# Attention and routed experts on one core: a third buffer of attention terms, a new order of work in every turn, and the last weight blocks quantised earlier

### What does this kernel compute?

```python
x = x + attention(layernorm(x), ctx, ctx, Wq, bq, Wk, bk, Wv, bv, Wo, bo)   # 16 heads, softmax within a sequence
h = layernorm(x) * gamma + beta
def bit_quant(W):
    scale = clip(mean(abs(W), axis=-1), 1e-5)
    return clip(round(W / scale), -1, 1) * scale
shared = silu(h @ bit_quant(shared_w1).T) @ bit_quant(shared_w2).T
probs = softmax(h @ router_w.T)                # 8 experts
e, gate = argmax(probs), max(probs)            # one expert per token
x = x + shared + gate * (silu(h @ bit_quant(expert_w1[e]).T) @ bit_quant(expert_w2[e]).T)
```

### What was edited?

Terms get a third slot in DRAM and a third buffer in SBUF, and the stores of queries and of keys get semaphores of their own per slot. The store of chunk c+3 now waits for the load of chunk c, and the load of chunk c+2 for the score products of chunk c-1. (The order in which the queue's issues stand is still store, then load.) The products of constants are gone. The order of the work in a turn is new on TensorE, ScalarE, VectorE and GpSimd: the two halves of a tile's scores are separate pieces that stand between other work, with a semaphore per half. The second norm's scaling moves from ScalarE to VectorE, two small sums and the token numbers move from VectorE to GpSimd, and some small steps are merged. Weight blocks 6, 7 and 8 are summed and quantised in turns 3, 4 and 5, in the bank that holds the attention's output.

```diff
+    SLOTS3 = 3
+        LATER = {3: 6, 4: 7, 5: 8}
...
+        def uses(c):
+            return (c // SLOTS3 + 1) * 16
...
-            def store_terms(c, r, used):
-                if used:
-                    sp.wait_ge(terms_loaded[r], twos(c, r, -2) * 5)
+            def store_terms(c):
+                s = c % SLOTS3
+                if c >= SLOTS3:
+                    sp.wait_ge(terms_loaded[s], uses(c - SLOTS3) * 5)
...
-            def load_terms(c, r, used):
-                sp.wait_ge(terms_stored[r], twos(c, r, 0) * 8)
+            def load_terms(c):
+                s = c % SLOTS3
+                sp.wait_ge(q_stored[s], uses(c) * 4)
+                sp.wait_ge(k_stored[s], uses(c) * 4)
                 carry_waits(sp)
-                if used:
-                    sp.wait_ge(st_done, (c - 1) * 4)
+                if c >= SLOTS3:
+                    for hh in range(2):
+                        sp.wait_ge(st_done[hh], (c - SLOTS3 + 1) * 2)
...
-            def keep_awake(times):
-                for _ in range(times):
-                    mm(M2[:, 128:512], identb[:, :], sel[:].rearrange("p a b c -> p (a b c)")[:, 0:384], start=True, stop=True)
             def turn_negmax(T, i, before_it):
                 before_it()
-                keep_awake(3)
...
             def body(c, r, k):                       # TensorE, as it is after
+                if has(k - 1):
+                    attend(c * 2 - 1, 1 - r, 1)
+                turn_x(c + 3, ...); proj_v(c + 1, ...)
+                scores_a(c * 2 + 1, 1, 0)
+                proj_q(c + 3, 1 - r)
+                scores_st(c * 2, 0, 1)
+                turn_n2(c - 2, ...)
+                scores_a(c * 2 + 1, 1, 1)
+                scores_st(c * 2, 0, 0)
+                proj_k(c + 3, ...); route(c - 2, ...)
+                attend(c * 2, r, 0)
+                turn_negmax(c * 2 + 1, 1, ...)
+                turn_attn(c - 1, ...); count(c - 2, ...)
+                scores_a(c * 2 + 2, 0, 1)
+                scores_a(c * 2 + 2, 0, 0)
+                if k in LATER:
+                    pe.wait_ge(attn_done, c * 2 + 1)
+                    sums(LATER[k], AV)
+                scores_st(c * 2 + 1, 1, 1)
+                proj_o(c - 1, ...)
+                scores_st(c * 2 + 1, 1, 0)
+                turn_negmax(c * 2 + 2, 0, ...)
-                if k == NCH:
-                    pe.wait_ge(max_done, NT * 2)
-                    pe.wait_ge(e_done, NT * 2)
-                    for e in range(6, 9):
-                        sums(e, (A[0], A[1], ST[0])[e - 6])
...
             def body(c, r, k):                       # VectorE, its ends
-                    if k == NCH + 1:
-                        for e in range(6, 9):
-                            thresholds(e, (A[0], A[1], ST[0])[e - 6])
-                        quantise(6)
-                        quantise(7)
...
+                if k in LATER:
+                    thresholds(LATER[k], AV)
...
+                if k in LATER:
+                    quantise(LATER[k])
...
-            quantise(8)
             dve.wait_ge(tab_done, 1)
```

More of the change, by code:

```diff
@@ L211, in block_program @@
         c_loaded = [sem(f"c_loaded{i}") for i in range(4)]
-        terms_stored = [sem("terms_stored0"), sem("terms_stored1")]
-        terms_loaded = [sem("terms_loaded0"), sem("terms_loaded1")]
+        q_stored = [sem(f"q_stored{i}") for i in range(SLOTS3)]
+        k_stored = [sem(f"k_stored{i}") for i in range(SLOTS3)]
+        terms_loaded = [sem(f"terms_loaded{i}") for i in range(SLOTS3)]
         region_cleared = sem("region_cleared")
@@ L235, in block_program @@
         q_proj, k_proj, v_proj = sem("q_proj"), sem("k_proj"), sem("v_proj")
-        qk_hi_done = sem("qk_hi_done")
-        qk_lo_done = sem("qk_lo_done")
+        q_hi_done, k_hi_done = sem("q_hi_done"), sem("k_hi_done")
+        q_lo_done, k_lo_done = sem("q_lo_done"), sem("k_lo_done")
         v_done = sem("v_done")
-        a_done = sem("a_done")
-        max_done = sem("max_done")
+        a_done = [sem("a_done0"), sem("a_done1")]
+        max_done = [sem("max_done0"), sem("max_done1")]
         negmax_turned = sem("negmax_turned")
         negmaxT_ready = sem("negmaxT_ready")
-        st_done = sem("st_done")
-        e_done = sem("e_done")
+        st_done = [sem("st_done0"), sem("st_done1")]
+        e_done = [sem("e_done0"), sem("e_done1")]
         av_done = sem("av_done")
@@ L271, in block_program @@
         gate_chain = sem("gate_chain")
+        token_done = sem("token_done")
+        seen_chain = sem("seen_chain")
         place_chain = sem("place_chain")
@@ L400, in body @@
                 if has(k + 3):
-                    store_terms(c + 3, 1 - r, True)
+                    store_terms(c + 3)
                 if has(k + 2):
-                    load_terms(c + 2, r, True)
+                    if k == 0:
+                        sp.wait_ge(k_zeroed, 3)
+                    load_terms(c + 2)
             chunks(sp, body)
@@ L479, in _ @@
                 x_scale(c, c % 2, c)
+            nc.gpsimd.memset(k_t[:, 2], 0.0).then_inc(k_zeroed, 1)
             pool.wait_ge(bo_ready, 1)
@@ L487, in scale2, with add_seen, number_tokens @@
                 nc.gpsimd.tensor_tensor(rstd2[:, :], w2var[:, :], minus_half[:, :], ALU.pow).then_inc(rstd2_done, 1)
-                pool.wait_ge(rstd2_done, c * 2 + 1)
-                nc.gpsimd.tensor_tensor(nmr2[:, :], negmean2[:, :], rstd2[:, :], ALU.mult).then_inc(rstd2_done, 1)
+            def add_seen(c, k):
+                pool.wait_ge(onehot_done, c + 1)
+                if k >= 1:
+                    pool.wait_ge(seen_done, c)
+                nc.gpsimd.tensor_tensor(seen2[:, :], seen[:, :], onehot_b[:, 0, :], ALU.add).then_inc(seen_chain, 1)
+                pool.wait_ge(seen_chain, c + 1)
+                pool.wait_ge(pos_done, c + 1)
+                nc.gpsimd.tensor_tensor(seen[:, :], seen2[:, :], onehot_b[:, 1, :], ALU.add).then_inc(seen_done, 1)
+            def number_tokens(c, r, k):
+                if k == 0:
+                    pool.wait_ge(vconsts, 2)
+                if k >= 2:
+                    pool.wait_ge(scattered[r], twos(c, r, -2) * 2)
+                nc.gpsimd.iota(rows[:, r, :, TOKEN], pattern=[[TILE, 2]], base=c * CH, channel_multiplier=1,
+                               allow_small_or_imprecise_dtypes=True).then_inc(token_done, 1)
             def scatter(c, r, k):
@@ L496, in scatter @@
                 pool.wait_ge(row_done, c + 1)
+                pool.wait_ge(token_done, c + 1)
                 carry_waits(pool)
@@ L509, in body @@
                     x_scale(c + 4, r, k + 4)
+                if has(k - 2):
+                    add_seen(c - 2, k - 2)
                 if has(k - 1):
@@ L512, in body @@
                 if has(k - 2):
+                    number_tokens(c - 2, r, k - 2)
                     scatter(c - 2, r, k - 2)
@@ L562, in proj_v @@
                 last.then_inc(v_proj, 1)
[L564 to L577, removed]
@@ L579, in keep_awake, with scores_a @@
-            def keep_awake(times):
-                for _ in range(times):
-                    mm(M2[:, 128:512], identb[:, :], sel[:].rearrange("p a b c -> p (a b c)")[:, 0:384], start=True, stop=True)
+            def scores_a(T, i, hh):
+                s = T // 2 % SLOTS3
+                pe.wait_ge(terms_loaded[s], uses(T // 2) * 5)
+                if T >= 1:
+                    pe.wait_ge(max_done[hh], T)
+                for b in range(2):
+                    for q in (2 * hh, 2 * hh + 1):
+                        t0 = i * TILE + b * S
+                        last = mm(A[hh][b * S:(b + 1) * S, (q % 2) * 256:(q % 2 + 1) * 256],
+                                  q_t[:, s, q, t0:t0 + S], k_t[:, s, q, 2 * i + b].rearrange("p m s -> p (m s)"), start=True, stop=True,
+                                  skip_group_check=True)
+                last.then_inc(a_done[hh], 1)
@@ L584, in turn_negmax, with scores_st @@
             def turn_negmax(T, i, before_it):
                 before_it()
-                keep_awake(3)
-                pe.wait_ge(max_done, T * 2 + 2)
+                for hh in range(2):
+                    pe.wait_ge(max_done[hh], T + 1)
                 tr(M2[:, :].bitcast(BF16)[:, 0:P], negmax[:, i, :], identb[:, :]).then_inc(negmax_turned, 1)
-            def scores_st(T, r, i, k):
+            def scores_st(T, i, hh):
+                s = T // 2 % SLOTS3
                 pe.wait_ge(negmaxT_ready, T + 1)
-                for hh in range(2):
[L594 to L606, removed]
@@ L608, in attend @@
-            def attend(T, r, i, k):
-                pe.wait_ge(e_done, T * 2 + 2)
-                if k >= 1:
+                if T >= 1:
+                    pe.wait_ge(e_done[hh], T)
+                for pr in range(4):
+                    pair = 4 * hh + pr
+                    q, m = pair // 2, (pair % 2) * 2
```

(157 more changed lines are left out.)

139 lines of the change are left out of this document (54 added, 85 removed).

### What did one profiled run look like?

The page is one execution under the profiler, slowest core; times in us unless marked ns, Lnnn a source line. Parts: engine busy times, 40 slices in busy tenths (PEclk is TensorE's granted clock), DMA queues, the critical chain, the costliest instruction groups (busy, mean ns, idle before and its releaser), DMA issues.

```text
span 352.9 us, 10604 instructions
## 1 busy us (share of the span) xinstructions
PE 268.6 (76%) x3493; PEld 225.1 (64%) x3494; DVE 193.9 (55%) x857; ACT 182.2 (52%) x449; POOL 123.5 (35%) x176
## 2 busy tenths in 40 slices
PE   1585996786898989897978878978503979799860
PEld 0383875575787868675767766767402978689860
DVE  4433337566567757774675556644692445445540
ACT  1436064462676657665756654572003867577730
POOL 7910011020453245323522342244120246546562
PEclk9999999896999999999999998985555899999995
DMA  7144664763555345434533562000003334434210
GB/s 240 35 104 136 160 222 155 192 174 78 121 135 124 80 113 139 119 84 114 141 97 90 131 166 50 19 33 31 30 30 101 91 99 122 115 81 129 79 38 0
DMA packets 64496, 37.05 MB, mean 105 GB/s; under 512 B 36782, under 2 KB 59570, under 8 KB 64192
## 3 DMA queue, kind: packets, MB, share of 16 engines
q1 hardware_dynamic: 61632, 30.07, 33.1%
q0 software_dynamic: 2816, 6.37, 5.2%
HBM read 20.60 MB, written 16.33 MB: 105 GB/s over the span
## 4 chain that ended last, share of the span: by engine, by line
PE 36%; SPq 25%; DMA 13%; issue 8%; DVE 8%; ACT 5%; POOL 3%; POOLq 0%; DVEq 0%; ACTq 0%
SPq L365 14%; DMA k_t<-qk_terms 11%; PE bank L801 9%; SPq L374 7%; PE bank L782 3%; PE bank L667 3%; PE bank L787 3%; PE bank L669 2%; PE bank L615 2%; PE bank L672 2%; PE bank L547 2%; PE bank L574 2%; PE bank L599 1%; SPq L391 1%; SPq L372 1%
## 5 line engine op out<-in xcount | busy, mean ns | idle before, releaser
L524 POOL DMA_INDIRECT out<-o_rows,o_idx x40 | 39.4, 984 | 48.1 <-DVE o_idx L1348 40.6
L1052 DVE TENSOR_REDUCE negmax<-bank 128x8 bf16<-128x512 f32 x64 | 42.1, 684 | 18.7 <-PE bank L574 18.6
L487 POOL TENSOR_TENSOR rstd<-w2var,minus_half 128x2 f32<-128x2 f32 x16 | 11.2, 700 | 106.8 <-DVE w2var L1094 106.8
L881 ACT ACTIVATE e_t<-bank,lne 128x512 f32<-128x512 f32 x64 | 42.3, 684 | 8.5 <-PE bank L603 8.3
L499 POOL DMA_INDIRECT rows_by_expert<-rows,dest x32 | 32.1, 1003 | 22.9 <-issue 13.9
L801 PE MATMUL bank<-t,g 128*128 128x128 f32 (+1 forms) x320 | 39.9, 278 | 0.0
L615 PE MATMUL bank<-v_t,e_t 128*64 128x18 f32 x1024 | 36.3, 214 | 4.3 <-DVE attn L1064 3.9
L615 PEld LDWEIGHTS bank<-v_t,e_t 128*64 128x64 f32 x1024 | 33.8, 140 | 8.2 <-ACT e_t L881 4.5
L801 PEld LDWEIGHTS bank<-t,g 128*128 128x128 f32 x320 | 37.4, 192 | 0.0
L599 PE MATMUL bank<-negmaxT,sel 128*128 128x128 bf16 x256 | 35.6, 229 | 0.9 <-ACT negmaxT L875 0.8
L603 PE MATMUL bank<-q_t,k_t 128*128 128x64 f16 x512 | 35.8, 200 | 0.0
(11 more groups left out here) (166 smaller groups left out, 627.6 us busy)
## 6 DMA issues: line engine op xcount, KB each, us to landing
qk_terms<-qk_hl SPq DMA_DIRECT2D x128, 64.0 KB
in_rows<-rows_by_expert SPq DMA_DIRECT2D x40, 130.0 KB, 2.1
q_t<-qk_terms SPq DMA_DIRECT2D x16, 256.0 KB
k_t<-qk_terms SPq DMA_DIRECT2D x64, 64.0 KB
w_in<-in_ffn SPq DMA_DIRECT2D x3, 768.0 KB, 5.2
rows_by_expert<-zeros SPq DMA_DIRECT2D x8, 130.0 KB, 2.6
x_all<-in_x SPq DMA_DIRECT2D x1, 1024.0 KB, 6.1
c_t<-in_ctx SPq DMA_DIRECT2D x1, 1024.0 KB, 8.6
```

Of the source, the lines that this page charges most:

```text
L524: nc.gpsimd.indirect_dma_start(out, bass.IndirectOffsetOnAxis(ap=o_idx[:, r, i:i + 1], axis=0), o_rows[:, r, i, :], None, bounds_check=TOK ...
L881: fn(e_t[:, i, hh].rearrange("p a b c -> p (a b c)"), ST[hh][:, :], ACT.Exp, bias=lne_col, scale=SCALE).then_inc(e_done, 1)
L1052: v.tensor_reduce(negmax[:, i, 8 * hh:8 * hh + 8], A[hh][:, :].rearrange("p (a b) -> p a b", b=S), X, ALU.max, negate=True).then_inc(max_d ...
```

### How long did it take before?

| what | value |
|---|---|
| time, median of 3 runs (lowest to highest) | 351.84 us (351.09 to 352.25) |
| the profiled execution's own time | 354.8 us |
| its span in the profile | 352.9 us |
| TensorE busy | 268.6 us (76%) |
| VectorE busy | 193.9 us (55%) |
| ScalarE busy | 182.2 us (52%) |
| GpSimd busy | 123.5 us (35%) |
| TensorE busy in 90 to 130 us | 35.68 of 40 us, granted clock 1.00 |
| TensorE busy in 50 to 90 us | 30.36 of 40 us, granted clock 0.87 |
| TensorE busy in 225 to 245 us | 16.33 of 20 us, granted clock 0.75 |
| chain that ended last, largest shares | TensorE 36%, SyncE's queue 25%, transfers 13% |

### Faster or slower?

New time over old: 1.028, so slower.

The changed kernel takes 365.01 us (median of 10 runs, 359.20 to 368.58) against 352.31 us before (median of 10, 351.09 to 356.74). The ratio is 1.028, with a 95% interval of 1.0222 to 1.0339: it is slower, where 329 us had been forecast. The ratio compares the fast runs of both kernels, those within 1.5% of each one's fastest, and so it is less than that of the medians. The profiled execution took 372.4 us, more than any of the ten, so its turns are on the whole longer than those of a usual execution.

A forecast was written before the change was run, and what follows sets the result against it. Two rings were taken to bind the turns at nearly one pace: SyncE's queue, and TensorE with its exchanges with VectorE and ScalarE. 351.8 - 18 (turns) - 11.5 (end) + 6 (blocks in turns) = 328 us; predicted 329, range 313 to 346 us.

The forecast's parts named there:

- The products of constants: TensorE's turns: six products a turn at 339 ns, 2.0 us of some 10.4 us of busy TensorE, part of it in waits.
- its own sum: Whole kernel: 351.8 - 18 - 11.5 + 6 = 328 us; the prediction then stated 329 us.
- turns of 10.3 us in place of 11.7: Turns of attention: 1.3 us less over some 14 turns, 18 us.
- The new order: TensorE's turns: score halves placed between other work should hide part of the waits; no size of its own given.
- the way to the other side: Turns: without filler TensorE's clock falls and in-order sequences wait on each other; turns 12.6 us, time 359 us; slower 0.10.
- The third buffer: SyncE's queue in the turns: takes the landing out of its ring, leaves about 7.5 us of issues, wins about 0.5 us a turn.
- The last weight blocks: Blocks 6 to 8: 11.5 us leave the end, about 2 us each come back in turns 3 to 5, 6 us.
- The first term: End of the kernel: sums and quantising of blocks 6 to 8 lie on the chain for 11.5 us, and all goes.

### Why was the prediction wrong?

The forecast was 329 us (its own sum gave 328); the kernel took 365.0 us. The main cause is TensorE's clock: the change took out the products of constants and at the same time opened idle gaps ahead of the attention's products (`attend`), and in that kernel the granted clock fell in nearly every turn. With three such products put into each of these gaps, the changed kernel took 350.5 us, 14.5 us less; the clock of the later turns went from 0.87 to 1.00 in all but one, and a turn from 13.17 to 11.62 us. It is the clock and not the filler itself: with the sums of the last blocks put back at the end and no filler, two turns of the changed kernel kept 1.00, and they took 11.61 us, where the turns beside them, at 0.87, took 13.1 to 13.2 us.

The clock makes the kernel slower than it was, but it is the smaller part of the miss. Of the 36 us between the forecast and the measurement the clock is 14.5 us; the other 21 us are missing in the run with filler already. The forecast counted on turns of 10.3 us in place of 11.7, a win of 18 us, and at full clock a turn of the changed kernel takes 11.6 us: nearly all of that win was not there to be had.

- **The products of constants.** The prediction priced them at 2.0 us a turn of a busy TensorE, and the shorter turn was to come from taking them out. This is the step that failed first. They stood ahead of a wait for the row maxima, and filled it. With the third buffer and the old order, taking them out left a turn at 11.3 us (11.2 us with them), at a clock of 1.00 both times; their time became a wait for the maxima of VectorE. TensorE's busy share was read as its limit, but a turn was a ring through VectorE and ScalarE, and filler in a wait counts as busy.
- **The new order.** It was to hide part of the waits, and it opened one. Before, the next tile's score products stood between a tile's transposed scores and the attend that needs their exponentials, so that ScalarE's exponentials (0.68 us each half) ran while TensorE had work. After, little or nothing stands there: over the eight turns from 119 to 225 us TensorE idled 15.8 us ahead of attend, 2.0 us a turn. At full clock a turn of the new order is 11.62 us with filler and 11.61 us without, against 11.18 and 11.3 us for the old order with the same three buffers. So it is a loss of 0.3 to 0.4 us a turn even without the clock. (The small steps that moved between engines came with the new order, and no run tells their part from it.)
- **The clock.** The prediction named it, together with new waits, as the way to the other side, with turns of 12.6 us and 359 us, and gave slower a chance of 0.10. The mechanism was right and far too little weight was on it. Within a turn of the changed kernel the clock is 1.00, then 0.50 behind the idle gap, then back; the sixteen products of the value projection take 1.05 us where the clock is low and 0.61 us in other turns. The whole executions bear it out: of all executions of the changed kernel the fastest took 359.2 us with a mean clock of 0.873, the slowest 372.4 us with 0.815. The Trainium skill, page "TensorE: Matmul & The Clock Gate", Part 1, says that the array's clock is throttled by default and that activity releases it; the trace agrees, with 0.50 behind a gap and 1.00 in nearly all later turns once the gaps hold work.
- **The filler or the order?** Neither alone made the whole loss. Without the filler, in the old order, the kernel with three buffers lost 1.4% (its ratio to the kernel before went from 0.9865 to 1.0008), at 0.82 of the clock in the first turns, but the later turns kept 1.00. In the new order nearly every turn loses the clock. Whether the new order would keep its clock without filler and without idle gaps was not reached: two attempts to move attend later only moved the waits (404.0 and 373.4 us, with about 1.1 us or more of idle time in one piece in a turn).
- **The third buffer.** It was to win about 0.5 us a turn, and it did. Alone it took the kernel from 351.2 to 347.1 us, and a turn from about 11.7 to 11.18 us; SyncE's queue has 7% of its chain in place of 25%.
- **The last weight blocks.** At the end 11.5 us were to go, and 6 us to come back in turns 3 to 5. The first term was mis-sized: the sums of the blocks had run beside the last chunk's norm, which needs the time anyway. From the last output projection to its routing it was 11.6 us before and is 5.4 us after, so 6.2 us went; and of these a part is not the blocks', since in the changed kernel with the blocks put back at the end it is 9.1 us, 3.7 us more than without them (at a clock of 0.84 there, against 0.50 before). In a turn the sums cost 12.95 - 11.62 = 1.3 us at full clock, 4 us for three. So between nothing and 2 us is left of 5.5, and none showed in the time: with the blocks put back at the end the changed kernel took 367.0 us.

Put together, the third buffer alone gives 347.1 us. The run with filler, at full clock in nearly all later turns, took 350.5 us; the difference of 3.4 us is left for the new order and the blocks together. Without that filler the clock makes it 365.0 us.

### What carries over to other kernels?

Products that nobody reads are not free time to be won: look at what they stand in front of, and whether the engine would only wait there; in one and the same order their removal shortened no turn, and the granted clock of the early turns fell. When work is reordered, ask for each engine's hand-over what stands between the producer and the consumer; an exponential of 0.7 us with nothing behind it is an idle TensorE, twice a turn. And before removing work from the tail, see what else runs beside it: only what is longer than its neighbour is won.

### What did the runs show of the hardware that was not expected?

In the changed kernel TensorE stood idle for 0.8 to 1.3 us ahead of attend, twice in a turn, and its granted clock fell to 0.50 once in nearly every turn; with three small products in each gap all later turns but one kept 1.00. The same gaps did not lower it each time: of two neighbouring turns with the same work and gaps of 0.80 and 1.24 us, one ran at 1.00 in 11.61 us and the next at 0.87 in 13.16 us. An old order with waits of up to 1.0 us kept 1.00 in all its later turns up to 205 us. Which property of the gaps decides it was not settled.
